# A two-layer graph network: edge passes written out chunk by chunk, with another split of the gathered columns

### Which function is being tuned?

```python
h = relu(layernorm(x))
for l in (1, 2):
    msg = h[src] @ W_msg[l] + edge_attr @ W_edge[l]       # 400000 x 96
    agg = segment_max(msg, dst); agg[empty] = 0
    h = leaky_relu(agg + h @ W_root[l] + b[l])
out = x + h
```

### What was edited?

The loops of GpSimd, PE and SyncE in the edge passes are written out, so that every chunk k has its own numbers. With that, layer 2 alternates 22 and 21 gathered columns, where it had 22, 21, 22; layer 1 keeps 22. VectorE copies 144 edges a chunk in layer 1 as before, and 208 in layer 2 instead of 192; ScalarE has the rest, 240 in layer 1 as before, and in layer 2 176 or 304 where it had 192 or 320. ScalarE loads its addresses 16 at a time behind two loads of 8; VectorE stays with 8. SyncE fetches the penalties of a chunk by DMA, where ScalarE copied them. Some semaphore increments that stood between waits go.

```diff
-FULL, LEFT = divmod(CHUNKS, RING)
-LAST = LEFT - 1
-POOL_COLUMNS = [[22, 22, 22], [22, 21, 22]]
-ACT_FROM = [[272, 272, 272], [320, 192, 320]]
+LAST = CHUNKS - 1
+BARE = 2
+POOL_COLUMNS = [[22], [22, 21]]
+DVE_ROWS = [144, 208]
-LOADED = 8
+LOADED, ACT_LOADED = 8, 16
...
-    return range(first, last, LOADED)
+    return [(at, LOADED) for at in range(first, last, LOADED)]
+
+
+def long_batches(first, last):
+
+
+    return batches(first, first + ACT_LOADED) + [(at, ACT_LOADED) for at in range(first + ACT_LOADED, last, ACT_LOADED)]
...
-                s.tg = POOL_COLUMNS[layer]
-                s.act_from = ACT_FROM[layer]
+                shares = POOL_COLUMNS[layer]
+                s.tg = [shares[k % len(shares)] for k in range(CHUNKS - BARE)] + [T] * BARE
                 s.dve_from = [(tg - FROM) * P for tg in s.tg]
-                assert all(first < last for first, last in zip(s.dve_from, s.act_from))
+                s.act_from = [first + DVE_ROWS[layer] for first in s.dve_from]
...
+            def pen_loads(ph, k):
+
+                wait_slot(sp, ph.columns, T * (k - RING + 1))
+                sp.dma_start(pen[:, k % RING, :], penalty[:, T * k:T * (k + 1)]).then_inc(ph.pen_loaded[k % RING], 16)
...
-                step(0)
-                with pool.Fori(1, FULL) as i:
-                    step(i)
-                step(FULL, LEFT, last=True)
+                for k in range(CHUNKS):
+                    c = k % RING
+                    pool.wait_ge(ph.ids_loaded[c], 16 * (k // RING + 1))
+
+                    wait_slot(pool, ph.msg_ready, NQ * (k - RING + 1))
+                    for t in range(ph.tg[k]):
+                        pool.indirect_dma_start(
+                            out=rows[:, c, t * D:(t + 1) * D], out_offset=None, in_=table,
+                            in_offset=bass.IndirectOffsetOnAxis(ap=ids[:, c, t:t + 1], axis=0),
+                        ).then_inc(gathered_by(ph, k, t), 16)
...
-                        wait_slot(act, ph.columns, T * (k - RING + 1))
-                        act.copy(pen[:, c, :], penalty[:, bass.ds(T * k, T)]).then_inc(ph.pen_ready, 1)
-
-                        if not last:
-
-                            wait_slot(act, ph.msg_ready, NQ * (k - RING + 1))
-                            act.wait_ge(ph.picks_loaded[c], 16 * (i + 1))
-                            apart(act)
-                            parts = batches(ph.act_from[c], PICKS * P)
-                            ready = [addresses(act, c, at) for at in parts[:2]]
...
+                    if ph.tg[k] < T:
+
+                        wait_slot(act, ph.msg_ready, NQ * (k - RING + 1))
+                        act.wait_ge(ph.picks_loaded[c], 16 * (k // RING + 1))
+                        parts = long_batches(ph.act_from[k], PICKS * P)
+                        ready = [addresses(act, c, *part) for part in parts[:2]]
```

More of the change, by code:

```diff
@@ L110 @@
 assert NP * NODES == N and NG * GT == NODES and sum(TP_BANKS) == GT and NR % 2 == 0 and NSTEPS * NR == NG
-assert P * EPP == E and CHUNKS * T == EPP and LEFT > 0 and len(BANK_OF) == NQ and T % 4 == 1
-assert P % LOADED == 0 and all(a % LOADED == 0 for a in sum(ACT_FROM, []))
+assert P * EPP == E and CHUNKS * T == EPP and len(BANK_OF) == NQ and T % 4 == 1
+assert P % ACT_LOADED == 0 and all(n % ACT_LOADED == 0 for n in DVE_ROWS)
 def build(nc, x, src, dst, edge_attr, w_msg, w_edge, w_root, bias, out):
@@ L256, in __init__ @@
                 s.columns = sem(name + "_columns")
-                s.pen_ready = sem(name + "_pen_ready")
+                s.pen_loaded = sems(name + "_pen_loaded", RING)
                 s.seam_gathered, s.seam_maxed = sem(name + "_seam_gathered"), sem(name + "_seam_maxed")
@@ L269, in build, with addresses @@
         serial = itertools.count()
-        def addresses(engine, c, at):
-            registers = [engine.alloc_register(f"address{next(serial)}") for _ in range(LOADED)]
-            engine.load(registers, picks[0:1, c, at:at + LOADED])
+        def addresses(engine, c, at, size):
+            registers = [engine.alloc_register(f"address{next(serial)}") for _ in range(size)]
+            engine.load(registers, picks[0:1, c, at:at + size])
             return [engine.snap(r, donate=True, min_val=feat_at, max_val=feat_at + 4 * (N - 1),
@@ L285, in copies, with gathered_by, gathers @@
             return ins
-        def gathered_by(ph, last, c, t):
-            return ph.last_gathered[t // 4] if last and c == LAST else ph.gathered[c]
+        def gathered_by(ph, k, t):
+            return ph.last_gathered[t // 4] if k == LAST else ph.gathered[k % RING]
+        def gathers(ph, k):
+            return 16 * sum(ph.tg[j] for j in range(k % RING, k + 1, RING))
         def store_msg_rows(engine, ph, layer, it, b):
@@ L322, in norm_loads, with ids_loads @@
                     load_x(x_in[:, b, :], it, b)
-            def ids_loads(ph, i, c, picked=True):
-                k = RING * i + c
-                wait_slot(sp, ph.gathered[c], 16 * ph.tg[c] * i)
+            def ids_loads(ph, k):
+                c = k % RING
+                wait_slot(sp, ph.gathered[c], gathers(ph, k - RING) if k >= RING else 0)
                 sp.dma_start(ids[:, c, :], src_chunks[:, k, :]).then_inc(ph.ids_loaded[c], 16)
-                if not picked:
+                if ph.tg[k] == T:
                     return
@@ L333, in ids_loads @@
                 wait_slot(sp, ph.picked_by_dve, k - RING + 1)
-                apart(sp)
                 with nc.allow_non_contiguous_dma(reason="the addresses of a column onto one partition"):
                     sp.dma_start(picks[:, c, :].rearrange("o (t p) -> o t p", t=PICKS),
[L337 to L342, removed]
@@ L344, in edge_store, with attr_loads @@
-            def edge_store(ph, i, c, first=0, last=T):
-                sp.wait_ge(ph.columns, T * (RING * i + c) + last)
-                sp.dma_start(run_chunks[:, RING * i + c, first * D:last * D], run[:, c, first * D:last * D]
+                                 pick_table[:, PICKS * k:PICKS * (k + 1)].rearrange("p t -> t p")).then_inc(ph.picks_loaded[c], 16)
+            def attr_loads(ph, k):
+                wait_slot(sp, ph.turned, 2 * (k - RING + 1))
+                sp.dma_start(attr[:, k % RING, :], attr_chunks[:, k, :]).then_inc(ph.attr_loaded[k % RING], 16)
@@ L347, in edge_store @@
+            def pen_loads(ph, k):
+                wait_slot(sp, ph.columns, T * (k - RING + 1))
+                sp.dma_start(pen[:, k % RING, :], penalty[:, T * k:T * (k + 1)]).then_inc(ph.pen_loaded[k % RING], 16)
+            def edge_store(ph, k, first=0, last=T):
+                c = k % RING
+                sp.wait_ge(ph.columns, T * k + last)
+                sp.dma_start(run_chunks[:, k, first * D:last * D], run[:, c, first * D:last * D]
                              ).then_inc(ph.stored[c], 16)
@@ L349, in edge_pass @@
             def edge_pass(ph):
[L350 to L359, removed]
-                step(FULL, LEFT, last=True)
-                for c in range(LEFT, RING):
-                    edge_store(ph, FULL - 1, c)
@@ L363, in edge_pass @@
[L363 to L367, removed]
+                for k in range(RING):
+                    attr_loads(ph, k)
+                if ph is edges[0]:
+                    sp.wait_ge(consts_made, 1)
+                for k in range(RING):
+                    pen_loads(ph, k)
+                for k in range(RING, CHUNKS):
+                    ids_loads(ph, k)
+                    attr_loads(ph, k)
+                    edge_store(ph, k - RING)
+                    pen_loads(ph, k)
@@ L369, in x_loads @@
+                for k in range(CHUNKS - RING, LAST):
+                    edge_store(ph, k)
+                edge_store(ph, LAST, 0, TAIL)
+                edge_store(ph, LAST, TAIL, T)
             def x_loads():
@@ L385, in _ @@
             sp.wait_ge(table_stored, 16)
-            for c in range(RING):
-                ids_loads(edges[0], 0, c)
+            for k in range(RING):
+                ids_loads(edges[0], k)
             edge_pass(edges[0])
-            for c in range(RING):
-                ids_loads(edges[1], 0, c)
+            for k in range(RING):
+                ids_loads(edges[1], k)
             edge_pass(edges[1])
@@ L432, in gather_edges @@
                     pool.wait_ge(tables_stored[b], 16 * NSTEPS)
[L434 to L444, removed]
-                step(0)
-                with pool.Fori(1, FULL) as i:
-                    step(i)
-                step(FULL, LEFT, last=True)
+                for k in range(CHUNKS):
+                    c = k % RING
+                    pool.wait_ge(ph.ids_loaded[c], 16 * (k // RING + 1))
[5 more added lines that the diff above has]
+                        ).then_inc(gathered_by(ph, k, t), 16)
             def mend_seams(ph):
                 for c in range(RING):
-                    pool.wait_ge(ph.stored[c], 16 * (FULL + (c < LEFT) + (c == LAST)))
```

(163 more changed lines are left out.)

### What did one profiled run look like?

One profiled execution on the slowest core, in us unless ns is written; L12 is line 12 of the kernel. 1 busy time (PEld: TensorE's weight loads), 2 busy tenths in 40 slices (PEclk: granted clock), 3 DMA queues, 4 the chain that ended last, 5 costly groups with the idle time before them and its releaser, 6 DMA issues. The chain is left out here.

```text
span 7240.1 us, 165804 instructions
## 1 busy us (share of the span) xinstructions
PE 4017.1 (55%) x13948; PEld 2687.8 (37%) x13948; DVE 5390.4 (74%) x48924; ACT 6003.5 (83%) x59526; POOL 5402.2 (75%) x5725
## 2 busy tenths in 40 slices
PE   5666566566656656656654455445445445545544
PEld 4444444444434444444542232223233223333323
DVE  6888888888888888888447777777777777777763
ACT  5999888888888888888268888888888888888860
POOL 5777777777777777777677777777777777777776
PEclk9666666666666666666656666666666666666665
DMA  3333333333333333333323333333333333333333
GB/s 109 98 105 105 104 95 104 101 98 104 95 104 98 101 104 96 105 97 103 89 75 105 100 100 105 102 98 105 105 95 105 105 97 103 105 100 100 105 100 101
DMA packets 433872, 728.68 MB, mean 101 GB/s; under 512 B 264944, under 2 KB 277828, under 8 KB 400884
## 3 DMA queue, kind: packets, MB, share of 16 engines
q1 hardware_dynamic: 241528, 423.22, 18.3%
q0 software_dynamic: 181600, 279.30, 17.7%
q10 hardware_dynamic: 9756, 17.95, 0.8%
HBM read 397.99 MB, written 322.05 MB: 99 GB/s over the span
## 5 line engine op out<-in xcount | busy, mean ns | idle before, releaser
L441 POOL DMA_INDIRECT rows<-msg_table,ids x5471 | 5174.2, 946 | 1695.9 <-issue 1680.5
L284 ACT COPY pick_t<-feat_t 96x1 f32 x58384 | 5659.1, 187 | 583.6 <-issue 564.4
L284 DVE COPY pick_t<-feat_t 96x1 f32 x41328 | 2981.9, 141 | 818.9 <-issue 459.0
L600 PE MATMUL bank<-w_blocks,attr_t 128*128 128x384 f32 (+1 forms) x3500 | 1827.8, 613 | 3033.0 <-DMA rows<-msg_table,ids 1631.9
L1055 DVE SCALAR_TENSOR_TENSOR run<-run,pen,bank 128x96 f32<-128x96 f32 x6250 | 1892.4, 303 | 681.5 <-PE bank L603 629.7
L600 PEld LDWEIGHTS bank<-w_blocks,attr_t 128*128 128x128 f32 (+1 forms) x3500 | 792.0, 250 | 3720.8 <-DVE run L1055 2677.6
L603 PE MATMUL bank<-rows,ident 128*128 128x384 f32 (+1 forms) x3008 | 1410.2, 557 | 0.0
L603 PEld LDWEIGHTS bank<-rows,ident 128*128 128x128 f32 x3008 | 721.8, 240 | 581.0 <-issue 329.6
L1004 DVE TENSOR_TENSOR hot<-iota_bank,node_p 128x1125 bf16<-128x1125 f32 x375 | 462.5, 1233 | 0.2
L1008 DVE TENSOR_TENSOR hot<-iota_bank,node_j 128x900 bf16<-128x900 f32 x375 | 379.8, 1013 | 0.0
L610 PE MATMUL bank<-w_msg,pick_t 96*128 96x96 f32 x1558 | 377.1, 370 | 0.0
(11 more groups left out here) (98 smaller groups left out, 885.0 us busy)
## 6 DMA issues: line engine op xcount, KB each, us to landing
run_rows<-run SPq DMA_DIRECT2D x248, 1200.0 KB
attr<-in_edge_attr SPq DMA_DIRECT2D x250, 400.0 KB
rows<-msg_table,ids POOLq DMA_INDIRECT x5471, 2.5
msg_table<-msg_out ACTq DMA_DIRECT2D x40, 234.4 KB
out<-msg_out ACTq DMA_DIRECT2D x20, 234.4 KB
rows<-in_x SPq DMA_DIRECT2D x20, 210.0 KB
msg_out<-in_x SPq DMA_DIRECT2D x20, 210.0 KB
ids<-in_src SPq DMA_DIRECT2D x250, 12.5 KB
```

The lines of the kernel that those rows point to most:

```text
L284: ins = copy(pick_t[:, c, at + n:at + n + 1], feat_bytes[:, bass.ds(address - feat_at, 4)].bitcast(F32))
L441: pool.indirect_dma_start(out=rows[:, c, t * D:(t + 1) * D], out_offset=None, in_=table, in_offset=bass.IndirectOffsetOnAxis(ap=ids[:, c, ...
L600: pe.matmul(to, attr_t[0:n * DE, c, g * P:(g + 1) * P], w_blocks[layer][0:n * DE, 0:n * D], start=True, stop=False)
```

### How fast was the old version?

| | |
|---|---|
| time, median of 3 | 7241.24 us (7240.81 to 7245.85) |
| profiled execution, its own time | 7242.05 us |
| its span in the trace | 7240.1 us |
| GpSimd (POOL) busy | 5402.2 us, 75% |
| ScalarE (ACT) busy | 6003.5 us, 83% |
| VectorE (DVE) busy | 5390.4 us, 74% |
| TensorE (PE) busy | 4017.1 us, 55% |
| row gathers (L441), count, mean | 5471, 946 ns |
| ScalarE copies (L284), count, mean | 58384, 187 ns |
| VectorE copies (L284), count, mean | 41328, 141 ns |

### What happened to the run time?

The edit hardly moved the run time (-0.35%).

| | before | changed |
|---|---|---|
| time, median of 7 runs each | 7245.12 us (7240.81 to 7247.45) | 7220.97 us (7215.78 to 7222.11) |
| ratio, 95% interval | | 0.9965 (0.9955 to 0.9975) |
| profiled execution, its own time | 7242.05 us | 7216.9 us |
| its span | 7240.1 us | 7215.2 us |
| row gathers | 5471 | 5451 |

The account below looks back on a forecast made before the run. The prediction took GpSimd's row gathers to set the pace in both edge passes: 20 fewer at 1.248 us give 7241.2 - 25.0 = 7216 us, range 7203 to 7228 us, with layer 1 unmoved and the other engines keeping up.

Parts of the forecast that it names:

- The pace and the sum: Both edge passes: GpSimd's gathers, one every 1.248 us, set the time; twenty fewer in layer 2 take 25.0 us off.
- Writing out the passes costs and brings nothing: Edge passes: the loops of PE and SyncE lie off the path, so layer 1 should not move.
- The strongest way to a slower kernel: GpSimd's straight-line code: fetching costs 0.4 us in each of 250 chunks, 100 us added, about 7316 us; slower had chance 0.11.
- Both still fit in 26.8 us: Layer 2: ScalarE and VectorE, with the added copies, still finish a chunk's work within 26.8 us.
- its 3.2 us of waiting for PE: VectorE, 3900 to 7000 us: it waits 371.8 us in all for PE, 3.2 us a chunk.
- plus two more loads: VectorE in layer 2: two more loads a chunk, unpriced, besides 16 more copies at 1.1 us.
- ScalarE comes out even or better: ScalarE in layer 2: 0.5 us more copying a chunk, against losing the penalty copy and nearly half its register loads.

### Why was the prediction right, and which steps of it were not?

**The pace and the sum: right.** The prediction said that GpSimd's gathers set the time and that 20 fewer of them at 1.248 us take 25.0 us off, from 7241.2 to 7216 us. Measured were 24.2 us and 7220.97 us; most of the 5 us between the two times is that the kernel before measured 7245.12 us over seven executions. The traces show the gain in one place: layer 2's first gather starts at 3698.1 us in both, its last at 7086.4 us before and at 7061.4 us after, 25.0 us earlier. With the old split of layer 2 put back and all else of the change kept, the kernel took 7243.14 us, ratio 0.9998 (0.9989 to 1.0008) to the kernel before. The main cause of the gain is thus the 20 gathers that left GpSimd's queue in layer 2.

**Writing out the passes costs and brings nothing: right.** The strongest way to a slower kernel that the prediction named was 0.4 us a chunk for fetching GpSimd's straight-line code, about 7316 us. No gap ahead of a gather is longer than 0.3 us between 3900 and 7000 us, in the loop or without it, and the window holds 2484 gathers in both. Layer 1, where the numbers of gathers and copies stayed, starts its last gather at 3537.7 us before and 3537.6 us after. The Trainium skill, Runtime: NRT & Kernel Launch, section Instruction fetch mechanics, says that the sequencer fetches the next page of instructions by DMA while it executes the current one, and that what crossing a page boundary costs is mostly hidden. This trace agrees: the two instruction queues of its page moved 10.16 MB, 8.22 MB before, and no gather started later for it. The same section says that a taken branch to a target outside the two pages held stalls the fetch. GpSimd's loop of three chunks a turn showed no such stall; whether its target lay outside, no run here shows.

**"Both still fit in 26.8 us": missed, and hidden by the ring.** The prediction held that ScalarE and VectorE can do the work of a chunk of layer 2 in the time of its gathers. The compute chain needs 26.92 us a chunk: PE's last group of a chunk fell from 20.0 to 29.5 us behind the last gather in 112 chunks, 0.085 us a chunk. The mis-sized term is VectorE's. The prediction took its 3.2 us of waiting for PE as free and charged 1.1 us for 16 more copies "plus two more loads" without a price. Its work did rise by 1.1 us a chunk (2371.86 us in 115.5 chunks against 2229.67 us in 114.6). But its gaps ahead of copies rose too, from 284.0 to 482.3 us, 1.7 us a chunk. 1.1 + 1.7 us, and the 0.2 us by which the chunk is shorter, leave 0.2 us of 3.2 us by the mean, and the waits show 0.0. By the timelines from 3900 to 7000 us the rise is all in long gaps: those of 0.8 us and more went from 67 with 78.8 us to 225 with 295.1 us, two a chunk, while the shorter ones fell from 205.2 to 187.1 us. With the old split put back there were 42 long ones and 267.4 us in all, so they came with the split, not with the written-out passes, the long loads or the penalty DMAs. They stand at the start of a chunk, where VectorE used to wait for PE (3.31 us in one chunk, then a gap of 0.88 us) and now has gaps of 1.09 and 1.62 us; that a wait for PE had covered them is a reading, not shown. Letting ScalarE copy the penalties again in place of SyncE's DMAs took 6.0 of the 198 us off.

**"ScalarE comes out even or better": missed.** The prediction charged 0.5 us a chunk for its 5.3 more copies and set the penalty copy and nearly half of the register loads against it. The copies took 0.67 us a chunk more, the penalty copy gave 0.21 us back, and the gaps, with nearly half as many loads, rose from 2.1 to 2.4 us. So ScalarE needed 0.8 us more in a chunk that was 0.2 us shorter, and its wait of 1.1 us for PE was gone. With the old split put back, where it copies as many edges as before, its gaps were 323.0 us for 239.3 and its wait for PE 24.2 us for 127.9, so most of this did not come from the added copies. With its loads of 16 addresses made loads of 8 the kernel took the same time, 7217.60 us, with gaps of 263.5 us for 280.2 us, and 35.9 us of waiting for PE where the changed kernel has none. The count of loads was the wrong measure of those gaps; which of the other parts raised them was not isolated.

**How close it was.** At 0.085 us a chunk the loss used 12 of the 37 us that the ring gives; at 0.4 us a chunk, 49 us in 122 chunks, the sum would have failed. With 22, 21, 21 gathered columns in turn, 21 gathers fewer and ScalarE's mean share at 261 edges for 240, the kernel took 7449.44 us, 228 us more than the changed one: PE waited for ScalarE's copies, a chunk took 29.08 us, the ring's margin was used up by chunk 26, and GpSimd was held 232.9 us between 3900 and 7000 us. The changed split had a margin of 25 us left at the end of the layer.

### What carries over to other kernels?

Where one engine's count of equal instructions paces a kernel without gaps, count them: the time follows the count as long as the others keep up. The waits of the relieving engines are not all slack to be spent: price the gaps that come with the added work, and then compare the lag between producer and consumer early and late in a pass, since a drift of a tenth of a microsecond a chunk shows there and not in the time until the ring is full. A ring of three chunks covered 12 us of deficit for nothing here, but not the 2.5 us a chunk (29.08 against 26.6) that came with one more chunk of three at 21 gathers.

### What did the runs show of the hardware?

- A gather costs GpSimd 0.94 us and 0.30 us to the next in a loop and in straight-line code alike; only near the start of layer 1 six gathers take 2.1 to 4.2 us, in either trace. The Trainium skill, DMA: Bandwidth & Descriptors, section Latency and other measured facts, gives about 1 us to the first byte for DMAs from GpSimd and puts it down to the overhead of their emission there. The 0.94 us of this trace are of that size, but they are the busy time of the issuing instruction; no run here shows the time to the first byte.
- Loading 16 addresses into registers at a time instead of 8 did not shorten ScalarE's gaps: 279 gaps of 280.2 us in all against 417 gaps of 263.5 us in all, in 3100 us.
- Once in a chunk VectorE and ScalarE have long gaps ahead of a copy within the same few microseconds: all 114 gaps of ScalarE of 1 us and more between 3900 and 7000 us lie within 5 us of one of VectorE of 0.8 us or more. Near 5023 us they are 1.09 and 1.62 us, and 2.12 us, while SyncE issues its run of loads and stores. Timeline of the changed kernel:

```profile
5023.47 0.57 DVE L290 COPY pick_t<-feat_t 96x1 f32 x8 [1.09 <-issue]
5025.66 0.27 DVE L290 COPY pick_t<-feat_t 96x1 f32 x3 [1.62 <-issue]
```

```profile
5025.95 0.65 ACT L290 COPY pick_t<-feat_t 96x1 f32 x6 [2.12 <-issue]
```

```profile
5022.38 1.34 SPq L339 DMA_DIRECT2D ids<-in_src  x1
5023.82 1.17 SPq L346 DMA_DIRECT2D picks<-pick_table  x1
5025.04 1.78 SPq L352 DMA_DIRECT2D attr<-in_edge_attr  x1
```

That loading addresses is slow while these transfers run would fit, and no run here tests it.
